# Slots' norm inside the last feed-forward layer, gamma and beta as columns on turned rows, resonator on turned tokens

### What is the reference?

```python
def _L3_attn_ref(x, lmlg, theta, last_conv_init):      # "resonator": here the sequence axis is the batch of 2
    seq_len, batch, dim = x.shape
    gamma = jnp.exp(-jnp.exp(lmlg))
    c = gamma * jnp.exp(1j * theta)
    n = jnp.arange(seq_len)[:, None]
    filt = c[None, :] ** n
    filt_fft = jnp.fft.fft(filt, n=2 * seq_len, axis=0)
    x_fft = jnp.fft.fft(x, n=2 * seq_len, axis=0)
    conv_filter_x = jnp.fft.ifft(filt_fft[:, None, :] * x_fft, axis=0)[:seq_len]
    ...
    conv_with_past = conv_filter_x + last_conv[None, :, :] * filt[:, None, :] * c[None, None, :]
    return conv_with_past.real * x

def _L3_ffn_ref(x, norm_g, norm_b, slot_g, slot_b, scale, slot_embeds, Wg, bg, Wu, bu, Wd, bd):   # soft mixture, twice
    x = _layernorm(x, norm_g, norm_b)
    se = _layernorm(slot_embeds, slot_g, slot_b) * scale          # 16 experts x 64 slots x 128
    logits = jnp.einsum('bnd,esd->bnes', x, se)
    dispatch = jax.nn.softmax(logits, axis=1)
    combine = jax.nn.softmax(logits.reshape(x.shape[0], x.shape[1], -1), axis=-1)
    slots = jnp.einsum('bnd,bnes->besd', x, dispatch)
    gate = jax.nn.gelu(jnp.einsum('besd,edf->besf', slots, Wg) + bg[None, :, None, :], approximate=False)
    up = jnp.einsum('besd,edf->besf', slots, Wu) + bu[None, :, None, :]
    eout = jnp.einsum('besf,efo->beso', gate * up, Wd) + bd[None, :, None, :]
    ...
    return jnp.einsum('bns,bso->bno', combine, eout)
```

### Which lines change?

The slots' stage goes. Its norm becomes an "aside" in ffn2b: at chosen steps n of the layer's loop over 16 tiles each engine does a piece of it, and its inputs are fetched in ln2c. Gamma and beta of the norms ln3a, ln3c and of the slots are kept as columns (one value for each feature row) and applied by ScalarE where it copies the turned rows out of PSUM. xn itself then has no gamma and beta, so the softmax's weighted sums over xn get them where they are copied out (`store_slots`; the weights of a sum add up to one). The resonator works on xnT with columns of 128 x 1 in place of rows of 128 x 128; its result is turned back on TensorE and added to X from PSUM, all on VectorE.

```diff
-def ffn_rms(nc, C, name, X, xnT, up, down, fetch=None):
+def ffn_rms(nc, C, name, X, xnT, up, down, fetch=None, make_aside=None):
...
+        aside = make_aside(S) if make_aside is not None else None
...
+                    if aside is not None:
+                        aside.tensor(pe, n)
...
+                    if aside is not None:
+                        aside.scalar(act, n)
...
                 for g in range(G):
+                    if g == 1 and aside is not None:
+                        aside.gpsimd(pool)
...
+                    if aside is not None:
+                        aside.vector(dve, n)
                 add(G - 1)
...
-def resonant_mixer(nc, C, X, xn):
+def resonant_mixer(nc, C, X, xnT):
...
+        lmlg, theta, last = (C.res_columns[:, n:n + 1] for n in range(3))
+        gamma, turns, angle = S.sb("gamma", [P, 1]), S.sb("turns", [P, 1]), S.sb("angle", [P, 1])
+        re_c, past0, past1 = S.sb("re_c", [P, 1]), S.sb("past0", [P, 1]), S.sb("past1", [P, 1])
+        both = S.sb("both", [P, SEQ])
+        yT = S.sb("yT", [P, TOK])
+        p = S.ps("p", [P, NCH, CH])
...
-
-            @block.gpsimd
-            def _(pool):
-                chain = Chain(pool, own_pool)
-                pool.wait_ge(past_done, 1)
-                chain.step(pool.tensor_tensor(y0[:, :, :], x0, per_feature(past0[:, :], TPB), ALU.add))
-                chain.step(pool.tensor_tensor(y0[:, :, :], y0[:, :, :], x0, ALU.mult))
-                pool.tensor_tensor(X[:, 0:TPB, :], X[:, 0:TPB, :], y0[:, :, :], ALU.add)
+                chain.step(dve.tensor_tensor(past1[:, :], past1[:, :], last, ALU.mult))
+                for c in range(2):
+                    x0 = slice(c * CH, (c + 1) * CH)
+                    dve.scalar_tensor_tensor(out=yT[:, x0], in0=xnT[:, x0], scalar=past0[:, 0:1], in1=xnT[:, x0],
+                                             op0=ALU.add, op1=ALU.mult).then_inc(made, 1)
+                for c in range(2):
+                    x0, x1 = slice(c * CH, (c + 1) * CH), slice(SEQ + c * CH, SEQ + (c + 1) * CH)
+                    dve.scalar_tensor_tensor(out=both[:, x0], in0=xnT[:, x0], scalar=re_c[:, 0:1], in1=xnT[:, x1],
+                                             op0=ALU.mult, op1=ALU.add).then_inc(mixed, 1)
+                for c in range(2):
+                    x0, x1 = slice(c * CH, (c + 1) * CH), slice(SEQ + c * CH, SEQ + (c + 1) * CH)
+                    dve.wait_ge(mixed, c + 1)
+                    dve.scalar_tensor_tensor(out=yT[:, x1], in0=both[:, x0], scalar=past1[:, 0:1], in1=xnT[:, x1],
+                                             op0=ALU.add, op1=ALU.mult).then_inc(made, 1)
+                for c in range(NCH):
+                    t = slice(c * TPC, (c + 1) * TPC)
+                    dve.wait_ge(turned, c + 1)
+                    dve.tensor_tensor(X[:, t, :], X[:, t, :], p[:, c, :].rearrange("p (t d) -> p t d", d=D), ALU.add)
+
+            @block.tensor
+            def _(pe):
+                for c in range(NCH):
+                    pe.wait_ge(made, c + 1)
+                    for k in range(TPC):
+                        mm = pe.transpose(p[:, c, k * P:(k + 1) * P], yT[:, c * CH + k * P:c * CH + (k + 1) * P], C.ident[:, :])
+                    mm.then_inc(turned, 1)
...
-def slot_directions(nc, C, E, se_parts):
...
-        normalise(nc, C, "slots_norm", E.raw, E.raw, seT, gamma=gamma[:, :], beta=beta[:, :], tiles=ST)
...
+    def vector(self, dve, n):
+        E, C = self.E, self.C
+        if n == 3:
+            dve.wait_ge(E.early, 48)
+            dve.tensor_scalar(self.columns[:, 0:1], C.slot_columns[:, 0:1], C.scale[:, 0:1], None, ALU.mult).then_inc(self.columns_ok, 1)
+            dve.tensor_scalar(self.columns[:, 1:2], C.slot_columns[:, 1:2], C.scale[:, 0:1], None, ALU.mult).then_inc(self.columns_ok, 1)
+            for t in range(ST):
+                ins = dve.bn_stats(self.stats[:, t, :], E.raw[:, t, :])
+            ins.then_inc(self.counted, 1)
+        elif n == 4:
+            dve.wait_ge(self.counted, 1)
+            for t in range(ST):
+                ins = dve.bn_aggr(self.moments[:, t, :], self.stats[:, t, :])
+            ins.then_inc(self.measured, 1)
+        elif n in (7, 8):
+            dve.wait_ge(self.scaled, 1)
+            for t in range((n - 7) * TPC, (n - 6) * TPC):
+                ins = dve.tensor_scalar(E.raw[:, t, :], E.raw[:, t, :], self.moments[:, t, 0:1], self.factor[:, t:t + 1],
+                                        ALU.subtract, ALU.mult)
+            ins.then_inc(self.normed, 1)
+        elif n in (13, 14):
+            at = slice((n - 13) * CH, (n - 12) * CH)
+            dve.wait_ge(self.high_done, n - 12)
+            dve.tensor_tensor(self.se_parts[1][:, at], self.seT[:, at], self.se_parts[0][:, at].bitcast(F32), ALU.subtract)
+
+    def gpsimd(self, pool):
+        pool.wait_ge(self.measured, 1)
+        pool.tensor_scalar(self.spread[:, :], self.moments[:, :, 1], 1.0, LN_EPS, ALU.mult, ALU.add).then_inc(self.spread_ok, 1)
+        pool.wait_ge(self.spread_ok, 1)
+        pool.tensor_tensor(self.factor[:, :], self.spread[:, :], self.C.neg_half[:, 0:ST], ALU.pow).then_inc(self.scaled, 1)
+
+    def tensor(self, pe, n):
+        E, C = self.E, self.C
+        if n == 4:
+            pe.wait_ge(E.early, 48)
+            pe.transpose(self.p[:, 0, 0:2 * SE * MSF], E.b_rows[:, :], C.ident[0:2 * SE * MSF, 0:2 * SE * MSF]
+                         ).then_inc(self.b_turned, 1)
+        elif n in (10, 11):
+            g = n - 10
+            pe.wait_ge(self.b_stored, 1)
+            pe.wait_ge(self.normed, g + 1)
+            for k in range(TPC):
+                mm = pe.transpose(self.p[:, g, k * P:(k + 1) * P], E.raw[:, g * TPC + k, :], C.ident[:, :])
+            mm.then_inc(self.turned, 1)
+
+    def scalar(self, act, n):
+        E = self.E
+        if n == 6:
+            act.wait_ge(self.b_turned, 1)
+            act.copy(E.b_cols[:, :], self.p[:, 0, 0:2 * SE * MSF]).then_inc(self.b_stored, 1)
+        elif n in (11, 12):
+            g = n - 11
+            at = slice(g * CH, (g + 1) * CH)
+            act.wait_ge(self.columns_ok, 2)
+            act.wait_ge(self.turned, g + 1)
+            act.activation(self.seT[:, at], self.p[:, g, :], ACT.Identity, bias=self.columns[:, 1:2], scale=self.columns[:, 0:1]
+                           ).then_inc(self.stored, 1)
+            act.wait_ge(self.stored, g + 1)
+            act.copy(self.se_parts[0][:, at], self.seT[:, at]).then_inc(self.high_done, 1)
...
-                    act.copy(slotsT[:, g % 2 * 8:g % 2 * 8 + 8, g // 2, :], bank[:, :].rearrange("p (e s) -> p e s", s=SLOT)
-                             ).then_inc(z_stored, 1)
+                    act.activation(slotsT[:, g % 2 * 8:g % 2 * 8 + 8, g // 2, :], bank[:, :].rearrange("p (e s) -> p e s", s=SLOT),
+                                   ACT.Identity, bias=C.norm_columns[:, 1:2], scale=C.norm_columns[:, 0:1]).then_inc(z_stored, 1)
...
+                pe.wait_ge(E.fetched, 16 * SLOT_FETCHES)
...
-             + [(C.row[r], I[r].partition_broadcast(P)) for r in ROWS])
+                (C.scale[:, :], I["L3_ffn_scale"].partition_broadcast(P))]
+             + [(all_columns[:, n:n + 1], I[r].unsqueeze(1)) for n, r in enumerate(COLUMNS)])
...
-                layer_norm("ln2c", again="rms")
-                ffn_rms(nc, C, "ffn2b", X, xnT, up2, down2, fetch=lambda sp: fetch_slot_experts(sp, I, E))
                 se_parts = [T.sb(f"se_{part}", [P, NSLOT], F32R) for part in ("high", "low")]
-                slot_directions(nc, C, E, se_parts)
-                layer_norm("ln3a", again="layer", gamma=C.row["L3_ffn_norm_g"], beta=C.row["L3_ffn_norm_b"])
+                layer_norm("ln2c", again="rms", fetch=lambda sp: fetch_slot_embeddings(sp, I, E))
+                ffn_rms(nc, C, "ffn2b", X, xnT, up2, down2, fetch=lambda sp: fetch_slot_experts(sp, I, E),
+                        make_aside=lambda S: SlotDirections(nc, C, S, E, se_parts))
+                layer_norm("ln3a", again="layer", columns=C.norm_columns)
                 soft_moe_ffn(nc, C, E, "ffn3a", X, xn, xnT, se_parts)
                 layer_norm("ln3b")
-                resonant_mixer(nc, C, X, xn)
-                layer_norm("ln3c", again="layer", gamma=C.row["L3_ffn_norm_g"], beta=C.row["L3_ffn_norm_b"])
+                resonant_mixer(nc, C, X, xnT)
+                layer_norm("ln3c", again="layer", columns=C.norm_columns)
```

More of the change, by code:

```diff
@@ L118, in per_feature, with normalise @@
     return row.unsqueeze(1).to_broadcast([P, tiles, row.shape[1]])
-def normalise(nc, C, name, src, dst, dstT=None, again=None, gamma=None, beta=None, columns=None, tiles=NT):
+def normalise(nc, C, name, src, dst, dstT=None, again=None, gamma=None, beta=None, columns=None, tiles=NT, fetch=None):
     HALF = tiles // 2
@@ L138, in normalise, with _ @@
         with nc.Block() as block:
+            if fetch is not None:
+                @block.sync
+                def _(sp):
+                    fetch(sp)
```

(51 more changed lines are left out.)

### What did one profiled run look like?

How to read it: one execution, slowest core, us unless ns; L and a number is a source line. 1 busy time by engine, 2 the same in 40 slices (tenths; PEclk the granted TensorE clock), 3 DMA queues, 4 the chain that set the end, 5 groups by cost and what they waited for, 6 DMA issues and landing times. The chain is left out here.

```text
span 2415.5 us, 38870 instructions
## 1 busy us (share of the span) xinstructions
PE 2028.3 (84%) x13805; PEld 1328.1 (55%) x13805; DVE 1601.8 (66%) x3156; ACT 1299.8 (54%) x2475; POOL 486.0 (20%) x512
## 2 busy tenths in 40 slices
PE   5785473899999974679999999999999975994898
PEld 3454371333333324566666666666666664883788
DVE  6775445888888832557777777777777756457545
ACT  4113242377777762457666666666666643442443
POOL 2001333222122213442222222222222121002000
PEclk8897685799999995789999999999999986997899
DMA  8000023011011001100000000000000030000000
GB/s 181 0 0 1 25 62 123 21 38 29 28 28 33 24 3 46 41 17 3 5 5 7 5 5 5 8 5 5 5 8 5 1 123 1 1 1 1 1 1 19
DMA packets 74056, 55.69 MB, mean 23 GB/s; under 512 B 23663, under 2 KB 65583, under 8 KB 73743
## 3 DMA queue, kind: packets, MB, share of 16 engines
q1 hardware_dynamic: 71374, 48.11, 7.3%
q0 software_dynamic: 2496, 5.13, 0.7%
HBM read 37.97 MB, written 13.93 MB: 21 GB/s over the span
## 5 line engine op out<-in xcount | busy, mean ns | idle before, releaser
L1926 DVE CUSTOM_DVE_ANT_0 mix_h_weights<-mix_h_p_s,mix_h_bias 128x1024 f32<-128x1024 f32 x256 | 312.7, 1222 | 231.0 <-PE mix_h_p_s L1763 179.7
L1459 ACT ACTIVATE mix_a_e<-mix_a_p_e 128x512 f32<-128x512 f32 (+3 forms) x768 | 328.1, 499 | 124.3 <-PE mix_a_p_e L1411 118.6
L1875 ACT ACTIVATE mix_h_weights<-mix_h_weights,mix_h_neg_max 128x1024 f32<-128x1024 f32 x256 | 294.7, 1151 | 89.4 <-DVE mix_h_neg_max L1926 88.9
L1763 PE MATMUL mix_h_p_s<-mix_h_k,mix_h_q 128*128 128x512 f32 x1024 | 332.6, 446 | 2.9 <-POOL mix_h_k L1713 2.9
L1487 DVE TENSOR_REDUCE mix_a_part_max<-mix_a_p_s 128x2 f32<-128x1024 f32 (+1 forms) x256 | 282.5, 1152 | 24.6 <-PE mix_a_p_s L1387 16.1
L1774 PE MATMUL mix_h_p_t<-ident,mix_h_weights 128*128 128x128 f32 x2048 | 265.4, 272 | 0.0
L1763 PEld LDWEIGHTS mix_h_p_s<-mix_h_k,mix_h_q 128*128 128x128 f32 x1024 | 180.4, 189 | 152.8 <-issue 129.2
L1774 PEld LDWEIGHTS mix_h_p_t<-ident,mix_h_weights 128*128 128x128 f32 x2048 | 239.0, 141 | 35.5 <-issue 0.8
L1791 PE MATMUL mix_h_p_y<-mix_h_turned,mix_h_V 128*64 128x512 f32 x1024 | 247.7, 605 | 0.0
L1867 ACT COPY mix_h_turned<-mix_h_p_t 128x512 f32<-128x512 f32 x256 | 149.7, 585 | 169.9 <-PE mix_h_p_t L1774 168.3
L1411 PE MATMUL mix_a_p_e<-mix_qs,mix_ks 50*128 50x512 bf16 (+3 forms) x768 | 186.1, 331 | 15.4 <-ACT mix_a_e L1459 10.7
(11 more groups left out here) (573 smaller groups left out, 3585.8 us busy)
## 6 DMA issues: line engine op xcount, KB each, us to landing
ffn_raw<-in_L_ffn_W_dram SPq DMA_DIRECT2D x8, 512.0 KB, 7.4
mix_qs<-mix_q SPq DMA_DIRECT2D x32, 96.0 KB
mix_ks<-mix_k SPq DMA_DIRECT2D x32, 96.0 KB
mix_qs<-mix_q SPq DMA_DIRECT2D x32, 64.0 KB
mix_ks<-mix_k SPq DMA_DIRECT2D x32, 64.0 KB
ffn_wo<-in_L_attn_Wo_dram SPq DMA_DIRECT2D x64, 32.0 KB, 1.9
ffn_wg<-in_L_ffn_Wg_dram SPq DMA_DIRECT2D x4, 512.0 KB, 6.8
ffn_wu<-in_L_ffn_Wu_dram SPq DMA_DIRECT2D x4, 512.0 KB, 6.8
```

What stands on the lines that cost most here:

```text
L1459: act.activation(e[:, (m * NG + n) % 3, j % 2 * 2 + j // 2, 0:w], p_e[at % 3][:, 0:w], ACT.Exp).then_inc(e_done, 1)
L1763: mm = pe.matmul(slot[:, keys], q1[u % 2][:, queries], k[u % 2][:, keys], start=(part == 0), stop=stop, skip_group_check=True)
L1875: act.activation(weights[g % 3][:, :], weights[g % 3][:, :], ACT.Exp, bias=neg_max[:, g % 4:g % 4 + 1], scale=-1.0, accum_out=sums[u % 2][ ...
L1926: dve.tensor_tensor_reduce(weights[g % 3][:, :], p_s[t % 2][:, :], bias[u % 2][:, at:at + SEQ], 1.0, 3.0e38, ALU.add, ALU.min, neg_max[:, ...
```

### How fast was the old version?

| what | value |
|---|---|
| time, median of 3 runs | 2417.51 us (2415.73 to 2423.8) |
| the profiled execution's own time | 2417.18 us |
| its span in the profile | 2415.5 us |
| TensorE busy (matmuls) | 2028.3 us, 84% |
| VectorE busy | 1601.8 us, 66% |
| ScalarE busy | 1299.8 us, 54% |
| GpSimd busy | 486.0 us, 20% |

### Faster or slower?

The edit saved 1.3% of the run time.

The changed kernel takes 2388.07 us (median of four runs, 2386.89 to 2396.31) against 2420.66 us for the kernel before (four runs, 2415.73 to 2427.09). The ratio is 0.9868, with a 95% interval from 0.985 to 0.9887. That is about 31.9 us of 2417.51 us, and the range that was forecast holds it. Times of both kernels fall into two groups 8 to 9 us apart (before 2415.73 and 2417.51 against 2423.8 and 2427.09 us, after 2386.89 to 2388.33 against 2396.31 us), and within either group the two differ by 29 us, so some 3 of the 31.9 us seem to come from how the few runs fell. The profiled execution took 2387.82 us.

What follows compares the result with a forecast made beforehand. Bound by chains between barriers, one engine at a time, mostly VectorE. Slots' stage 12 us, norms 11.2 us and resonator 7 us sum to 30.2 us off, giving 2387 us, range 2379 to 2396 us.

Steps and rivals of the forecast that it cites:

- The slots' norm inside ffn2b: Slots' stage into ffn2b: 14.5 us go, its work mostly fits slack beside TensorE's steps, so 12 us remain.
- its one estimate: In ffn2b: eight TensorE turns, two steps with extra ScalarE copies and VectorE's statistics do not fit the slack, 2.5 us.
- The norms: ln3a and ln3c: with gamma and beta on ScalarE each becomes as long as ln3b, 5.6 us each, 11.2 us.
- The resonator: Resonator's stage: wide operations start 1.3 us earlier with columns and take 6.6 us in place of 12.3 us; 7 us.
- The way to be slower: ffn2b and column copies: 20 table loads of 1.28 us, all 10 us of the aside lengthen ffn2b; 2420 us; slower 0.01.

### Why was the prediction right?

The forecast was 2387 us, from 12 us for the slots' stage, 11.2 us for the two norms and 7 us for the resonator, 30.2 us in all. The kernel took 2388.07 us, a ratio of 0.9868 (0.985 to 0.9887), and the spans of the two profiles differ by 29.5 us. The main cause is that work was taken off chains in which one engine worked at a time between barriers: 14.52 us of the slots' stage, 5.61 and 5.82 us in the norms and 7.73 us in the resonator, 33.7 us in all, of which 1.64 us in ffn2b and 3.45 us in the two soft mixtures were given back. The runs show it part by part: with the slots' norm back in a stage of its own 13.4 us came back in that stage and ffn2b, with gamma and beta back on rows 11.44 us in the two norms, with the old resonator 7.73 us in its stage.

- **The slots' norm inside ffn2b: 12 us forecast, 12.9 us measured.** The step was right, and its one estimate, 2.5 us for what would not fit, was too high: ffn2b grew from 34.95 to 36.59 us, 1.64 us. The estimate charged all three engines. The trace charges TensorE, which set the steps: the three steps in which it turned rows of the slots and of the biases (a turn that the estimate left out) took 2.18, 2.23 and 2.24 us in place of 1.79 us, 1.28 us together. ScalarE's two double copies (0.77 and 0.62 us each) lengthened no step. Not all of the rest is the aside's: 0.23 us stands in a step ahead of its first work, and with the norm back in its own stage ffn2b lost 1.09 us, not 1.64 us.
- **The norms: 11.2 us forecast, 11.43 us measured.** Reading the length of ln3a with columns from ln3b, which has no gamma and beta, was right: eight operations of VectorE with gamma and beta, 0.69 us each, left the chain of each norm. The copy with two columns takes 0.78 us in place of 0.59 us, but ln3a with it lasts 11.33 us, as ln3b without it (11.34 us).
- **The resonator: 7 us forecast, 7.73 us measured.** The columns reached the wide operations after 3.39 us in place of 5.25 us, 1.9 us earlier in place of the 1.3 us assumed, and these took 6.45 us where 6.6 us were assumed. That the old ones took 12.3 us was read and not explained. The cause is GpSimd: with its three operations moved to VectorE and nothing else changed, VectorE's operations of 3.25 us took 1.23 us, and the stage went from 18.31 to 15.91 us. So about 2.4 of the 7.7 us come from leaving GpSimd out, 1.9 us from the columns, and the other 3.5 us from fewer and shorter passes (6.45 us in place of 9.92 us for eight operations on VectorE alone). The turns back on TensorE, which the forecast put at nothing, cost nothing: they ran beside VectorE's operations. The Trainium skill's "GPSIMD Engine Reference" (Specifications) says that GpSimd shares its SBUF interfaces with VectorE and collides with its instructions of two SBUF inputs; these are such, and the trace agrees (3.25 us beside GpSimd, 1.23 us without).
- **What the sum left out: the mixtures, 1.83 and 1.62 us longer.** They were taken as unchanged. About 1.46 us of the first and 1.44 us of the second is a start of the experts at half the clock, 0.50, which the kernel before did not have in its profile; the rest is about the longer pause of TensorE ahead of them, 1.91 and 1.61 us in place of 1.42 us. The longer copy of the slots' rows (0.78 in place of 0.58 us) explains 0.19 us of the pause; 0.29 us of it, seen ahead of the first mixture's experts alone, goes with the slots' norm inside ffn2b: all five kernels that have the norm there show it, and none of the three with the norm in its own stage; how stays unexplained. The longer copy does not explain the clock: the same copy in the kernel before left the clock at 1.00 in both mixtures, and a plain copy in the changed kernel left it at 0.50 in both. The cause of the clock's fall is open.
- **The way to be slower** needed two table loads of ScalarE for each of the ten new copies with columns beside Gelu or Exp, 25.6 us, and a ffn2b longer by all 10 us of the slots' work. Neither came: both kernels load tables 19 times, and ffn2b grew by 1.64 us.

The total came out closer than its parts, by luck: the gains were 1.9 us larger than forecast ahead of the mixtures (12.9 + 11.43 + 7.73 against 30.2), and the mixtures took 3.45 us back. The untouched part ahead of ln2c was 0.91 us shorter in that execution.

### What carries over to other kernels?

Here a short stage between barriers cost its whole length; put into a neighbour that one engine sets, it cost about what it asked of that engine, 1.1 to 1.6 us for 14.52 us. A sibling stage that already lacks the work (here a norm without gamma and beta) is a good price list: 5.6 us were read from it, 5.61 and 5.82 us came. When VectorE and GpSimd split a job on the same tiles, look whether VectorE's operations are longer than alone: here giving GpSimd three of eight operations was slower than doing all eight on VectorE.

### What was not expected of the hardware?

- An operation of VectorE on 128x1024 elements took 1.23 us alone and 3.25 us beside GpSimd, whose own took 3.2 us; the ends of the operations look like turns.
- TensorE's clock fell to 0.50 around a pause of 1.42 us in one kernel (the changed one with the plain copy, second mixture) and stayed at 1.00 over pauses of 1.61 us in another (the one before with the longer copy, both mixtures). Over eight profiles it fell at 10 of 16 starts of that stage, and each fall cost the stage 1.4 to 1.6 us, on 25.5 us.
- The part of the program ahead of ln2c, in which the kernels differ only by the first loads, took 1945.95 to 1948.59 us in seven profiles and 1954.29 us in one; this spread of 8.3 us is larger than most of the single effects studied here.
